# Where an attention stage first waits for its rows of ones, and the order of first maxima and first fill

### What does this kernel compute?

```
scores = q @ k.T * scale            # masked attention: scores + mask
attn   = softmax(scores, axis=-1)
out    = attn @ v
```

### What was edited?

Three places of the attention stage change. SyncE issues the loads of mask_q behind those of group 0 instead of group 1. TensorE's wait for the rows of ones (`set_up`) stays ahead of all its work in the causal stage; in the others it moves to the head of the first group of the loop, where the second product begins. VectorE takes the first maxima and negates them ahead of its first fill.

```diff
@@ sync
-            for g in range(2):
-                load_group(0, g)
+            load_group(0, 0)
             if mask is not None:
                 for qi in range(nqt):
                     load_mask_q(0, qi)
+            load_group(0, 1)
             for g in range(2):
                 load_values(0, g)
@@ tensor
-            if small:
+            if causal:
                 pe.wait_ge(set_up, 16 * n_ones)
             if seeded:
                 pe.wait_ge(loaded[0], loads_done(0, 0))
@@ tensor
             def group(b, g):
                 r = g % RING
+                if small and not causal and first(b, g):
+                    pe.wait_ge(set_up, 16 * n_ones)
                 if small:
                     pe.wait_ge(row_in, 48 * at(b, g, 1, 1))
@@ vector
+            maxima(0, 0, range(NCH))
+            negate(0, 0)
             if by_vector:
                 dve.wait_ge(opened, B_BANKS)
                 for s in range(LEAD):
                     if s in by_vector:
                         fill(0, 0, s, 1)
-            maxima(0, 0, range(NCH))
-            negate(0, 0)
             maxima(0, 1, range(NCH))
```

### Where does the old version spend its time?

One profiled execution on the slowest core, in us unless ns is written; L12 is line 12 of the kernel. 1 busy time (PEld: TensorE's weight loads), 2 busy tenths in 40 slices (PEclk: granted clock), 3 DMA queues, 4 the chain that ended last, 5 costly groups with the idle time before them and its releaser, 6 DMA issues. The chain is left out here.

```text
span 5094.2 us, 69502 instructions
## 1 busy us (share of the span) xinstructions
PE 4249.6 (83%) x20468; PEld 2010.7 (39%) x20468; DVE 2899.7 (57%) x6454; ACT 2381.9 (47%) x4625; POOL 1406.3 (28%) x1234
## 2 busy tenths in 40 slices
PE   7679755698688996896969799999988978589986
PEld 5323445395542323562324233333335644212223
DVE  4458474303558883005850477878753355388866
ACT  4447331243234774332743354545542245359992
POOL 3112141212030001112110287878880312200001
PEclk9769877799887997996989899999998989679998
DMA  8645112453073333665433312112111254823321
GB/s 299 152 103 131 31 45 34 161 192 125 14 254 76 95 80 106 249 203 171 107 79 151 108 59 74 59 59 73 59 36 37 78 154 99 300 74 97 101 70 36
DMA packets 462044, 564.36 MB, mean 111 GB/s; under 512 B 80868, under 2 KB 363988, under 8 KB 448772
## 3 DMA queue, kind: packets, MB, share of 16 engines
q1 hardware_dynamic: 454272, 525.35, 34.4%
q0 software_dynamic: 6384, 32.61, 2.1%
q10 hardware_dynamic: 1068, 2.66, 0.2%
HBM read 346.04 MB, written 200.54 MB: 107 GB/s over the span
## 5 line engine op out<-in xcount | busy, mean ns | idle before, releaser
L1193 POOL TENSOR_TENSOR lc_totals<-lc_totals,lc_weights 128x1024 f32<-128x1024 f32 (+1 forms) x320 | 625.6, 1955 | 163.8 <-DVE lc_totals L1142 131.1
L1102 ACT ACTIVATE lc_weights<-ps 128x1024 f32<-128x1024 f32 x384 | 393.2, 1024 | 439.8 <-PE ps L1019 426.8
L1123 DVE TENSOR_REDUCE lc_part_max<-ps 128x2 f32<-128x1024 f32 x384 | 466.1, 1214 | 203.6 <-PE ps L999 202.2
L1019 PE MATMUL ps<-lc_q,lc_k 64*128 64x512 f32 x1536 | 396.7, 595 | 0.0
L1029 PE MATMUL ps<-lc_weights,lc_v 128*64 128x512 f32 x1536 | 372.3, 606 | 0.0
L734 DVE TENSOR_REDUCE l1x_core_part_max<-ps 128x1 f32<-128x512 f32 x512 | 316.8, 681 | 77.7 <-PE ps L558 77.4
L730 DVE CUSTOM_DVE_ANT_0 l3x_core_unused<-ps,l3x_core_mask_q 128x512 f32<-128x512 f32 x512 | 330.7, 686 | 6.2 <-DVE l3x_core_row_max L738 4.9
L693 ACT ACTIVATE l3x_core_weights<-ps 128x512 f32<-128x512 f32 x512 | 325.0, 688 | 7.9 <-PE ps L626 7.5
L693 ACT ACTIVATE l1x_core_weights<-ps 128x512 f32<-128x512 f32 x512 | 266.1, 604 | 86.9 <-PE ps L626 86.8
L676 ACT ACTIVATE ps<-l3x_core_mask_k 128x512 f32<-128x512 f32 x384 | 268.1, 698 | 30.0 <-DMA l3x_core_mask_k<-in_mask_k 30.0
L558 PE MATMUL ps<-l3x_core_k,l3x_core_q 96*128 96x512 bf16 x512 | 214.8, 420 | 53.1 <-DVE l3x_core_part_max L730 38.1
(11 more groups left out here) (468 smaller groups left out, 8673.0 us busy)
## 6 DMA issues: line engine op xcount, KB each, us to landing
cf_w<-in_L1f_w SPq DMA_DIRECT2D x32, 1024.0 KB, 7.8
values<-proj_value SPq DMA_DIRECT2D x112, 256.0 KB, 3.1
lc_k<-latent_k SPq DMA_DIRECT2D x32, 768.0 KB, 6.7
lc_v<-latent_values SPq DMA_DIRECT2D x32, 768.0 KB, 5.0
k_parts<-proj_parts SPq DMA_DIRECT2D x56, 384.0 KB, 2.6
latent_k<-feed_staged SPq DMA_DIRECT2D x64, 256.0 KB
latent_values<-feed_staged SPq DMA_DIRECT2D x64, 256.0 KB
q_parts<-proj_parts SPq DMA_DIRECT2D x40, 384.0 KB, 2.9
```

Source lines behind the costliest of these rows:

```text
L1019: mm = nc.tensor.matmul(out[j], k_tile[g % RING][strip(j), i * P:(i + 1) * P], q_tile[g % RING][strip(j), :], start=False, stop=True)
L1102: nc.scalar.activation(weights[:, i % TILES, :, :], k.ps[:, B0 + (i % 2) * HEADS:B0 + (i % 2 + 1) * HEADS, 0:nq], ACT.Exp, scale=scale).th ...
L1123: nc.vector.reduce_max(own, k.ps[:, A0:A0 + HEADS, :], AX).then_inc(a_taken, 1)
L1193: nc.gpsimd.tensor_tensor(total, total, own, ALU.add).then_inc(added_by_pool, 1)
```

### How fast was the old version?

| what | value |
|---|---|
| time, median of 3 runs | 5089.19 us |
| the profiled execution: time, span | 5096.03 us, 5094.2 us |
| granted TensorE clock, mean | 0.888 of 2.4 GHz |
| busy: TensorE, VectorE, ScalarE, GpSimd | 4249.6, 2899.7, 2381.9, 1406.3 us |
| L730, maxima of masked attention, 512 of them | 330.7 us busy, 6.2 us idle before them |
| L734, maxima of l1x, 512 of them | 316.8 us busy, 77.7 us idle before them |
| TensorE in l1x, before its first scores | 15.19 us idle, ended by the keys (k_parts) |
| first issue of loads: pyr_coarse, pyr_core, l1x, l2a, l3x | 144.50, 326.40, 1530.52, 2379.87, 4433.49 us |

### Did it help?

Change in run time: -0.37%.

| | before | after |
|---|---|---|
| time, median of 9 runs | 5089.19 us (5087.92 to 5093.08) | 5072.96 us (5061.01 to 5077.54) |
| ratio after/before | | 0.9963, 95% interval 0.9953 to 0.9973 |
| the profiled execution: time, span | 5096.03, 5094.2 us | 5061.01, 5059.2 us |
| granted TensorE clock, mean | 0.888 | 0.893 |

The kernel became 16.2 us (0.37%) faster; the interval is 14 to 24 us. The two profiled executions lie 35 us apart, as the one of before is longer than all nine timed runs of before, and the one of after is the shortest of its nine. So the traces are compared stretch by stretch.

What follows compares the result with a forecast made beforehand. Stage starts were taken as held by VectorE's fill waiting for mask_k and TensorE's wait for the ones, masked attention's loop by the engines; 12 + 3 x 4 = 24 us off 5089.2 gives 5065 us, range 5055 to 5079.

Steps and rivals of the forecast that it cites:

- Masked attention: Start of masked attention: first maximum near 4447 instead of 4459.9, no longer behind the fill; the stage moves up about 12 us.
- the landing of mask_q: Masked attention: with one group (1.15 MB) less ahead, mask_q's first quarter lands at 4446 to 4448 us.
- strongest way to fail: mask_q still lands near 4452, saving 7 us; small stages save nothing, their group loads being the last arrival: 5082 us.
- The shift passes through the loop: Masked attention's loop is held by the engines (maxima idle 6.2 us in 337), so the 12 us shift should reach the end.
- The three small stages: pyr_coarse, pyr_core, l2a: without the wait for the rows of ones each starts 4 us earlier, an estimate from pyr_core.
- l1x: Start of stage l1x: the keys came last there, so moving the ones' wait saves nothing.
- The sum: All stages together: 12 + 3 x 4 = 24 us saved, 5089.2 - 24 = 5065 us, nothing added.

### Why was the prediction right in direction, and where its sizes were off?

The main cause: in masked attention VectorE's first maxima no longer stand behind a fill that waits for the transposed mask, mask_k. That stage's start, from its first load to the first product of its loop, became 13.6 us shorter of some 75.8. In three smaller stages TensorE's first scores no longer wait for the rows of ones, and those starts gave 10.2 us together. The kernel took 16.2 us less in one comparison (interval 14 to 24) and 21.1 us less in a second, beside 26 runs of the kernel before (15 to 29). All stage starts sum to 23.7 us less, inside both. The forecast was 24 us less, 5065 us with a range of 5055 to 5079; the measured median was 5073 us.

**Masked attention, forecast 12 us by an earlier first maximum.** The mechanism held, the size was low. The first maximum moved from 26.4 to 12.1 us after the stage's first load, and the loop behind it started 13.6 us earlier. The term that missed is the landing of mask_q. The forecast started from the median of its four transfers, 15.5 us after the issue or 18.5 us after the first load, took off 4 to 6 us for the group that is no longer ahead of it, and put the first quarter at 12.5 to 14.5 us. But VectorE needs only the first quarter to begin, and that one landed earlier than the median: 17.0 us after the first load before, 15.4 and 15.9 us in two more traces with both groups ahead of it, and 10.2 to 11.4 us in five with one group ahead. The 4 to 6 us for the group were right (some 5 us between these two sets), the start of the sum was 1.5 to 3.1 us too late. So after the change mask_q had landed, at 10.6 us, when TensorE's first scores came at 11.2 us, and the scores were what the first maximum waited for; they come behind the keys of group 0 (landed at 9.5 us) and the four products that open the banks.

The same term stood in the prediction's strongest way to fail: the DMA engines serve all queued transfers side by side, mask_q still lands 18.5 us after the first load, and 7 us are saved. With one group less ahead mask_q landed some 5 us earlier, so here its place in the queue did count. With VectorE's order changed alone and the loads as before, the first maximum stood at 15.5 us and the start was 10.1 us shorter. With the order of the loads changed alone nothing was saved (first maximum at 27.5 us), since the fill went on waiting for mask_k; on top of the new order it brought the last 2.5 to 3.5 us.

**The shift passes through the loop.** Right: the masked loop took 471.4 us before and 470.7 us after.

**The three small stages, forecast 4 us each.** The releaser was read rightly: without the ones' wait the first scores start on group 0's keys, 4.8, 3.7 and 4.3 us earlier in pyr_coarse, pyr_core and l2a. pyr_core and l2a kept 3.7 and 4.3 us at the loop. pyr_coarse kept 2.2 us, and here a step was missing: the loop also waits for the row of maxima, three transfers of 4 KB on the queue of the loads. That stage has shorter scores (256 and 128 columns, against 512), so its row was issued 13.4 us after the first load, while loads of the later groups kept the DMA engines busy until 17 to 18 us. The row was issued 4.8 us earlier than before but took 4.4 us to land instead of 1.8. With the loads of group 3 held back until the row was sent, its transfer took 1.8 us and the loop started 2.2 us earlier. The Trainium skill, "DMA: Bandwidth & Descriptors", section "Queues, rings and completion order", says that on each DMA engine descriptors are consumed in ring order; by that rule a small transfer issued behind large ones waits for them, and the trace agrees: 4.4 us behind the loads, 1.8 us without them.

**l1x, forecast nothing.** Right: its first scores came 10.0 us after the first load before and 9.6 after, its loop at 48.9 and 48.5 us.

**The sum.** By stage 13.6 + 2.2 + 3.7 + 4.3 = 23.8 us, beside 24. That it comes so near is luck: the errors of the masked stage (+1.6) and of pyr_coarse (-1.8) cancelled. Why the first comparison gave 16.2 us and not 24 is not settled. The savings of the starts are the same in two traces of the changed kernel (23.7 us each). In eight traces of all kernels the stretches outside the attention stages, which no edit touches, took between 3311.0 and 3322.8 us in all, and the kernel before took 5076 to 5094 us in the 26 runs of the second comparison. With a spread like that, nine runs leave some 5 us open. The parts add up as far as they can be told: moving the ones' wait alone gave 6.4 us and changing masked attention alone 11.4 us, 17.8 together, by their traces' starts 10.2 and 12.9.

### What carries over to other kernels?

Ahead of a loop, look at what stands first in each engine's program: an instruction that waits for a late transfer holds back all behind it, and moving it behind work whose inputs come sooner (10.1 us alone here) is worth more than reordering the transfers alone (nothing here, and 2.5 to 3.5 us on top of the first). For the first of several transfers issued together, the median time to landing is not its landing (15.5 against 14.5 us here); read that one transfer. And after a start has been moved forward, look for the next small transfer on the path: it may now meet the loads that it used to miss.

### What did the runs show of the hardware that was not expected?

The same 1,503 us of latent attention and the stages beside it, between l2a and l3a, took 5.2 us less in the trace after, with equal work and clock (windows view, before and after; the granted clock is the number behind the last busy time):

```profile
2597.55:4100.70 1503.15, 1357.84 (x6152) 574.07 (x6144) 875.08 (x1152) 614.72 (x762) 809.24 (x464) 0.94 0.23 76
```

```profile
2584.09:4082.04 1497.95, 1357.59 (x6152) 573.79 (x6144) 874.32 (x1152) 615.11 (x762) 809.60 (x464) 0.94 0.23 76
```

No engine's busy time moved by more than 0.8 us and the mean granted clock was 0.94 in both, so the 5.2 us are time in which engines stood, not slower work; what they waited for was not followed. It does not go with the change: in all eight traces this stretch took 1496.7 to 1503.2 us, and the shortest is of the kernel with only the order of the loads changed. The difference of 35 us between the two profiles had 11 us from outside the changed starts in it.
